# Relative attention: sums below the diagonal as a 64th bucket, and a new order of the steps

### What does this kernel compute?

```python
attn = q @ k.T + qL[bucket] + kL[bucket].T        # bucket = clip(j - i, -31, 31) + 31
attn = softmax(attn, axis=-1)
out = attn @ v
S = segment_sum(attn, bucket, 63)                 # per query: the sum of its probabilities in each bucket
out = out + S @ v_table
```

### What was edited?

The part below the diagonal within the diagonal block is no longer a product on TensorE. GpSimd masks the untransposed probabilities of that block, VectorE sums each row over 128 keys into column 0 of `bins`, and the existing transposes and the existing product with `bins_w` carry it, since row 0 of `bins_w` now holds the difference of the two ends. The transfer of the skewed buckets fills columns 1 to 63 only. `lower`, `v_step` and their semaphore are gone. The lists of steps are rearranged: `values` stands directly in front of `scores`, `s_neg` is made two units ahead, bias sums and norms move to other slots, and the transfers are reordered to match.

```diff
-LEAD = {..., "s_pos": 1, "s_neg": 1, ...}
+LEAD = {..., "s_pos": 1, "s_neg": 2, ...}
...
 RELATIVE_ORDER = [
-    ("scores", 0), ("o_T", 0), ("probs_T", 0), ("probs_T", 1), ("o_T", 1), ("y", 0), ("y_T", 0), ("values", 0), ("probs_T", 2), ("s_pos", 0), ("lower", 0), ("probs_T", 3), ("s_neg", 0),
-    ("scores", 1), ("band", 0), ("band", 1), ("probs_T", 4), ("probs_T", 5), ("g_pos", 0), ("values", 1), ("probs_T", 6), ("lower", 1), ("probs_T", 7), ("x_T", 0), ("y", 1), ("y_T", 1),
-    ("bins_T", 0), ("bins_T", 1), ("v", 0), ("x_T", 1),
-    ("scores", 2), ("probs_T", 8), ("probs_T", 9), ("values", 2), ("probs_T", 10), ("bins", 0), ("lower", 2), ("probs_T", 11), ("q", 0), ("out", 0), ("logits", 0),
-    ("scores", 3), ("probs_T", 12), ("probs_T", 13), ("g_low", 0), ("values", 3), ("probs_T", 14), ("g_up", 0), ("lower", 3), ("probs_T", 15), ("k", 0),
+    ("values", 0), ("scores", 0), ("x_T", 0), ("y", 0), ("probs_T", 0), ("probs_T", 1), ("g_low", 0), ("probs_T", 2), ("probs_T", 3), ("s_pos", 0),
+    ("values", 1), ("scores", 1), ("x_T", 1), ("y_T", 0), ("band", 0), ("band", 1), ("probs_T", 4), ("probs_T", 5), ("g_pos", 0),
+    ("probs_T", 6), ("probs_T", 7), ("g_up", 0), ("bins_T", 0), ("bins_T", 1), ("v", 0),
+    ("values", 2), ("scores", 2), ("o_T", 0), ("y", 1), ("y_T", 1), ("probs_T", 8), ("probs_T", 9), ("q", 0), ("probs_T", 10), ("probs_T", 11), ("bins", 0),
+    ("values", 3), ("scores", 3), ("o_T", 1), ("logits", 0), ("probs_T", 12), ("probs_T", 13), ("k", 0), ("out", 0), ("probs_T", 14), ("probs_T", 15), ("s_neg", 0),
 ]
...
 RELATIVE_VECTOR_ORDER = [
-    ("max", 0), ("max", 1), ("in_norm", 0), ("y", 0), ("s_pos", 0), ("probs_T", 3), ("s_neg", 0),
-    ("max", 2), ("max", 3), ("probs_T", 6), ("probs_T", 7), ("o", 0), ("y", 1), ("v", 0), ("y_stats", 0),
-    ("max", 4), ("max", 5), ("x", 0), ("bins", 0), ("probs_T", 11), ("out", 0), ("y_norm", 0), ("logits", 0),
-    ("max", 6), ("max", 7), ("g_up", 0), ("in_stats", 0), ("gate_end", 0), ("probs_T", 15),
+    ("max", 0), ("y", 0), ("max", 1), ("probs_T", 3), ("s_pos", 0), ("below", 0),
+    ("max", 2), ("max", 3), ("probs_T", 6), ("probs_T", 7), ("g_up", 0), ("o", 0), ("below", 1), ("v", 0), ("x", 0), ("x", 1),
+    ("max", 4), ("y", 1), ("max", 5), ("probs_T", 11), ("bins", 0), ("below", 2), ("in_stats", 0), ("y_stats", 0),
+    ("max", 6), ("logits", 0), ("max", 7), ("out", 0), ("probs_T", 15), ("s_neg", 0), ("below", 3), ("in_norm", 0), ("y_norm", 0), ("gate_end", 0),
 ]
...
-                skewed = bass.AP(src.tensor, src.offset, [[W4 + 1, P], [WIN, HG], [1, XB]])
-                sp.dma_start(bins[:, g % 2, t, :, :], skewed).then_inc(bins_in[t % 2], 16)
+                skewed = bass.AP(src.tensor, src.offset + 1, [[W4 + 1, P], [WIN, HG], [1, XB - 1]])
+                sp.dma_start(bins[:, g % 2, t, :, 1:XB], skewed).then_inc(bins_in[t % 2], 16)
...
-            def lower(b, g, t):
-                pe.wait_ge(masked, tile_number(b, g, t) + 1)
-                for h in range(HG):
-                    last = nc.tensor.matmul(ps_o[32 * h:32 * h + 32, t * P:(t + 1) * P], v_step[:, g, h, :], below[:, t % 2, h, :],
-                                            start=False, stop=True, skip_group_check=True)
-                last.then_inc(lowered, 1)
...
             def mask(b, g, t):
                 n = tile_number(b, g, t)
-                wait_copied(pool, b, g, "probs_T", range(HG * t, HG * t + HG))
+                hold(pool, exped, HG * n + HG, held)
                 if not (isinstance(n, int) and n < 2):
-                    pool.wait_ge(lowered, n - 1)
-                nc.gpsimd.tensor_tensor(below[:, t % 2, :, :], probT[:, t % 2, :, t * P:(t + 1) * P],
-                                        upper[:, :].unsqueeze(1).to_broadcast([P, HG, P]), ALU.mult).then_inc(masked, 1)
+                    pool.wait_ge(belowed, n - 1)
+                nc.gpsimd.tensor_tensor(below[:, t % 2, :, :], prob[:, t % 2, :, 32 + t * P:32 + (t + 1) * P],
+                                        under[:, :].unsqueeze(1).to_broadcast([P, HG, P]), ALU.mult).then_inc(masked, 1)
...
+            def under_sum(b, g, t):
+                dve.wait_ge(masked, tile_number(b, g, t) + 1)
+                nc.vector.reduce_sum(bins[:, g % 2, t, :, 0:1], below[:, t % 2, :, :], AX.X).then_inc(belowed, 1)
```

More of the change, by code:

```diff
@@ L1549, in _ @@
             rounds(nc.vector, first)
-LEAD = {"q": 3, "k": 3, "v": 2, "g_pos": 2, "g_low": 2, "g_up": 2, "s_pos": 1, "s_neg": 1, "band": 1, "bins_T": -1, "bins": -1, "out": -1,
+LEAD = {"q": 3, "k": 3, "v": 2, "g_pos": 2, "g_low": 2, "g_up": 2, "s_pos": 1, "s_neg": 2, "band": 1, "bins_T": -1, "bins": -1, "out": -1,
         "x_T": 3, "o_T": -5, "y": -6, "y_T": -7, "logits": -7}
@@ L1555 @@
 WHOLE = ("q", "v", "k", "g_pos", "g_low", "g_up", "s_neg", "s_pos", "bins", "x_T", "o_T", "y", "y_T", "logits")
-ROUND_AT = {"x": 1, "in_stats": 0, "in_norm": 1, "in_pow": 0, "x_T": 1, "with_bias": 0, "o_T": 1, "y": 2, "y_stats": 2, "y_pow": 2, "y_norm": 2,
+ROUND_AT = {"x": 1, "in_stats": 0, "in_norm": 0, "in_pow": 0, "x_T": 1, "with_bias": 0, "o_T": 1, "y": 2, "y_stats": 2, "y_pow": 2, "y_norm": 2,
             "y_T": 3, "logits": 3, "gate_exp": 3, "gate_end": 3}
@@ L1564 @@
     ("q", 0, 0), ("k", 0, 0), ("g_pos", 0, 0), ("g_low", 0, 0), ("g_up", 0, 0), ("q", 1, 0), ("k", 1, 0), ("v", 0, 0),
-    ("s_pos", 0, 0), ("s_neg", 0, 0), ("band", 0, 0), ("band", 0, 1), ("g_pos", 1, 0), ("g_low", 1, 0), ("g_up", 1, 0),
-    ("q", 2, 0), ("k", 2, 0),
+    ("s_neg", 0, 0), ("s_pos", 0, 0), ("band", 0, 0), ("band", 0, 1), ("g_low", 1, 0), ("g_up", 1, 0), ("g_pos", 1, 0),
+    ("q", 2, 0), ("k", 2, 0), ("s_neg", 1, 0),
 ]
 RELATIVE_ORDER = [
-    ("scores", 0), ("o_T", 0), ("probs_T", 0), ("probs_T", 1), ("o_T", 1), ("y", 0), ("y_T", 0), ("values", 0), ("probs_T", 2), ("s_pos", 0), ("lower", 0), ("probs_T", 3), ("s_neg", 0),
@@ L1576 @@
 ]
 RELATIVE_SCALAR_ORDER = [
[L1578 to L1581, removed]
+    ("x_T", 0), ("probs_T", 0), ("probs_T", 1), ("g_low", 0), ("exp", 0), ("exp", 1), ("probs_T", 2), ("x", 0),
@@ L1582 @@
+    ("x_T", 1), ("y_T", 0), ("band", 0), ("band", 1), ("probs_T", 4), ("probs_T", 5), ("g_pos", 0), ("exp", 2), ("exp", 3), ("x", 1), ("bins_T", 0), ("bins_T", 1),
+    ("o_T", 0), ("y_T", 1), ("probs_T", 8), ("probs_T", 9), ("exp", 4), ("q", 0), ("exp", 5), ("probs_T", 10),
+    ("o_T", 1), ("probs_T", 12), ("probs_T", 13), ("exp", 6), ("k", 0), ("exp", 7), ("probs_T", 14), ("gate_exp", 0),
 ]
 RELATIVE_VECTOR_ORDER = [
-    ("max", 0), ("max", 1), ("in_norm", 0), ("y", 0), ("s_pos", 0), ("probs_T", 3), ("s_neg", 0),
@@ L1621, in has_step @@
         return 0 <= u + LEAD[kind] < NG * B
-    lag = {"probs_T": 1, "mask": 1, "values": 2, "lower": 2, "home": 1}.get(kind)
+    lag = {"probs_T": 1, "mask": 1, "below": 1, "values": 2, "home": 1}.get(kind)
     tile = {"probs_T": k // HG}.get(kind, k)
@@ L1630, in relative_steps @@
     return [step for step in order if has_step(b, g, *step)]
-PAST_STEPS = [("probs_T", h) for h in range(HG)] + [("values", 0), ("lower", 0), ("values", 1), ("lower", 1), ("bins_T", 0), ("bins_T", 1), ("bins", 0), ("out", 0),
+PAST_STEPS = [("probs_T", h) for h in range(HG)] + [("values", 0), ("values", 1), ("bins_T", 0), ("bins_T", 1), ("bins", 0), ("out", 0),
               ("o_T", 0), ("o_T", 1), ("y", 0), ("y", 1), ("y_T", 0), ("y_T", 1), ("logits", 0)]
@@ L1696, in relative_stage @@
         ident = s.sb("ident", [P, P])
-        upper = s.sb("upper", [P, P])
+        under = s.sb("under", [P, P])
         iota = s.sb("iota", [P, P])
@@ L1703, in relative_stage @@
         vbase = s.sb("vbase", [P, 2, C])
-        v_step = s.sb("v_step", [P, NG, HG, 32])
         scale = s.sb("scale", [P, 4])
@@ L1810, in relative_stage @@
         valued = s.sem("valued")
-        lowered = s.sem("lowered")
+        belowed = s.sem("belowed")
         prob_out = [s.sem(f"prob_out{i}") for i in range(2)]
@@ L1815, in relative_stage @@
         first_loads = ((ident, const["ident"]), (whole_table, table_d), (rows, rows_d), (whole_base, base_d))
-        small_loads = ((upper, const["upper"]), (iota, const["iota"]), (number, const["token"]), (scale, const["row_scale"]),
+        small_loads = ((under, const["lower"]), (iota, const["iota"]), (number, const["token"]), (scale, const["row_scale"]),
                        (bins_w, bins_d), (bins_b, bins_base_d), (vbase, vbase_d))
@@ L1981, in unit @@
                     load_again(b - 1)
-                if has_step(b, g, "band", 0):
-                    bias_back(*unit_after(b, g, 1), 0)
+                if has_step(b, g, "in_stats", 0):
+                    load_x(b + 1)
                 home(b, g, 0)
@@ L1988, in unit @@
                 if has_step(b, g, "g_pos", 0):
-                    bias_out(*unit_after(b, g, 2), 1)
+                    for i in (1, 0):
+                        bias_out(*unit_after(b, g, 2), i)
                 home(b, g, 2)
                 if has_step(b, g, "g_pos", 0):
```

(78 more changed lines are left out.)

### Where does the old version spend its time?

The page is one execution under the profiler, slowest core; times in us unless marked ns, Lnnn a source line. Parts: engine busy times, 40 slices in busy tenths (PEclk is TensorE's granted clock), DMA queues, the critical chain, the costliest instruction groups (busy, mean ns, idle before and its releaser), DMA issues. The chain is left out here.

```text
span 3794.8 us, 92024 instructions
## 1 busy us (share of the span) xinstructions
PE 3512.8 (93%) x32996; PEld 2689.0 (71%) x32996; DVE 2414.5 (64%) x5317; ACT 1809.0 (48%) x3730; POOL 1208.3 (32%) x1135
## 2 busy tenths in 40 slices
PE   6999999999998889999995999999999798999998
PEld 3666666666665678888884777667767687888887
DVE  3676766766665666676653666666666576666664
ACT  1665665666664334444442555545545333444443
POOL 0222222222222262332421433333334344233332
PEclk9999999999999899999997999999999899999999
DMA  4565565565563324443422000000000213343441
GB/s 156 162 174 162 163 179 161 159 182 159 162 174 116 131 73 137 120 117 104 125 63 80 17 21 20 20 18 18 21 18 19 95 67 112 111 122 105 116 120 30
DMA packets 348611, 389.79 MB, mean 103 GB/s; under 512 B 155313, under 2 KB 292145, under 8 KB 334769
## 3 DMA queue, kind: packets, MB, share of 16 engines
q1 hardware_dynamic: 323634, 350.92, 30.0%
q0 software_dynamic: 24576, 33.57, 5.1%
HBM read 246.70 MB, written 137.69 MB: 101 GB/s over the span
## 5 line engine op out<-in xcount | busy, mean ns | idle before, releaser
L2324 POOL TENSOR_TENSOR a_below<-a_probT,a_upper 128x512 f32<-128x512 f32 x128 | 164.2, 1283 | 741.1 <-DVE a_probT L2524 549.8
L1420 POOL TENSOR_TENSOR b_prob<-b_prob,b_rinv 128x512 f32<-128x512 f32 (+1 forms) x256 | 237.8, 933 | 379.4 <-DVE b_rinv L1481 379.3
L2259 ACT ACTIVATE a_prob<-a_ps_s,a_low 128x512 f32<-128x512 f32 x512 | 318.3, 691 | 55.1 <-DVE a_low L2544 53.9
L2108 PE MATMUL a_ps_p<-a_ident,a_prob 128*128 128x128 f32 x2048 | 314.9, 287 | 13.2 <-ACT a_band L2236 9.0
L2544 DVE TENSOR_REDUCE a_low<-a_ps_s 128x2 f32<-128x1024 f32 x256 | 313.5, 1225 | 8.8
L1358 ACT ACTIVATE b_prob<-b_score,b_low 128x256 f32<-128x256 f32 (+1 forms) x512 | 241.6, 474 | 123.5 <-DVE b_low L1476 121.6
L2108 PEld LDWEIGHTS a_ps_p<-a_ident,a_prob 128*128 128x128 f32 x2048 | 221.7, 143 | 101.6 <-issue 75.3
L197 ACT ACTIVATE g_gelu<-g_ps_g 128x512 f32<-128x512 f32 x160 | 95.7, 598 | 380.9 <-PE g_ps_u L171 380.9
L197 ACT ACTIVATE f_gelu<-f_ps_g 128x512 f32<-128x512 f32 x160 | 95.7, 598 | 379.5 <-PE f_ps_u L171 379.5
L2232 ACT COPY a_probT<-a_ps_p 128x512 f32<-128x512 f32 x352 | 195.0, 590 | 170.6 <-PE a_ps_p L2108 170.0
L213 DVE TENSOR_TENSOR g_raw<-g_gelu,g_ps_u 128x512 f32<-128x512 f32 x160 | 110.0, 688 | 203.8 <-ACT g_gelu L197 191.5
(11 more groups left out here) (409 smaller groups left out, 10237.9 us busy)
## 6 DMA issues: line engine op xcount, KB each, us to landing
a_win<-band SPq DMA_DIRECT2D x128, 384.0 KB, 5.1
prob<-a_prob SPq DMA_DIRECT2D x128, 384.0 KB, 3.9
shift<-a_gbias SPq DMA_DIRECT2D x64, 256.0 KB, 2.1
a_shifted<-shift SPq DMA_DIRECT2D x256, 64.0 KB, 2.1
a_bins<-prob SPq DMA_DIRECT2D x128, 128.0 KB, 3.7
f_gT<-in_WgT SPq DMA_DIRECT2D x16, 1024.0 KB
f_uT<-in_WuT SPq DMA_DIRECT2D x16, 1024.0 KB
f_dT<-in_WdT SPq DMA_DIRECT2D x16, 1024.0 KB, 4.8
```

The lines of the kernel that those rows point to most:

```text
L1420: nc.gpsimd.tensor_tensor(part, part, by_row, ALU.mult).then_inc(divided, 1)
L2108: last = nc.tensor.transpose(bank[:, c * P:(c + 1) * P], prob[:, t % 2, h, 32 + c * P:32 + (c + 1) * P], ident[:, :])
L2259: nc.scalar.activation(prob[:, t % 2, h, 32:32 + T], ps_s[pair][:, r, :], ACT.Exp, bias=low[:, h:h + 1]).then_inc(exped, 1)
L2324: nc.gpsimd.tensor_tensor(below[:, t % 2, :, :], probT[:, t % 2, :, t * P:(t + 1) * P], upper[:, :].unsqueeze(1).to_broadcast([P, HG, P]), ...
```

### How long did it take before?

| what | value |
|---|---|
| median of 3 runs | 3787.42 us |
| the three runs | 3792.72, 3787.42, 3783.01 us |
| span of the profiled execution | 3794.8 us |
| TensorE busy (share of the span) | 3512.8 us (93%) |
| VectorE busy | 2414.5 us (64%) |
| ScalarE busy | 1809.0 us (48%) |
| GpSimd busy | 1208.3 us (32%) |

### What happened to the run time?

Change in run time: +1.4%.

The change made the kernel slower: 3838.74 us (median of 4 runs, 3832.29 to 3851.97) against 3789.57 us (median of 4 runs, 3783.01 to 3792.72). The ratio is 1.014, with a 95% interval of 1.0115 to 1.0165. The span of the profiled execution went from 3794.8 to 3842.3 us.

A forecast was written before the change was run, and what follows sets the result against it. The prediction took TensorE, with its steps in fixed order, to set the pace of the relative-attention stage. From 3787.4 us it took off 50 for the product and added 1, giving 3738 us, range 3712 to 3768.

The forecast's parts named there:

- TensorE's idle time should hardly change: Relative-attention stage: TensorE's idle time, 12.5 of 300 us, hardly changes as values fill the wait; at most 2 us added.
- A tile gives back between 0.36 and 0.46 us; I take 50 us: TensorE, relative-attention stage: dropping the masked product saves 46 to 59 us over 128 tiles, taken as 50.
- The sum should take about 0.62 us, 80 us in all, and VectorE stays behind TensorE.: VectorE, relative-attention stage: one 128x512 sum per tile, 80 us in all, takes VectorE from 67% to about 75%.
- The way to slower that the prediction named: Scores loop: the 0.62 us sum falls in on every tile, 79 us against 50 saved, giving 3817 us; slower 0.10.

### Why was the prediction wrong?

It forecast 3738 us, range 3712 to 3768; the kernel took 3838.74 us.

**The main cause.** In the changed kernel `values` stands directly in front of the scores, and it needs four copies of transposed probabilities, the third of which stands behind the second pair of exponentials in ScalarE's list in three of the four sections of a unit (one section per tile). So scores, two maxima, the second pair of exponentials, a copy, `values` and the next scores ran one after the other, and TensorE sat idle 95 us ahead of `values` until that copy. The copy had stood behind these exponentials before the change too; new is that the next scores have to wait for it. With only these three copies put ahead of the second pair of exponentials, and `values` left in front of the scores, the kernel took 3793.64 us, 0.9998 of the kernel before, instead of 1.014. With `values` put back behind the first two transposes of each section, ScalarE's list unchanged, it took 3803.56 us (1.003), and the scores themselves then waited 56.4 us for exponentials. Taking the wait away thus brings back the time of before and not the forecast saving, which is a second step that failed.

**"TensorE's idle time should hardly change": this is the step that failed first.** In the stage it went from 106 to 222 us. The prediction added at most 2 us for it: `values` would fill the wait for the exponentials ahead of the scores. It had looked at what runs in front of the scores, but not at what `values` itself waits for, nor at where that copy stands in ScalarE's list. The Trainium skill says in "PSUM — Partial Sum Buffer", section "Engine vs sequencer instructions", that the queues of ScalarE and VectorE are strictly first in, first out, and that matmuls start and complete in program order. The trace agrees: the next step on TensorE began at 634.99 us, behind the transposes that the copy reads, and the copy began at 637.12, after four exponentials.

**"A tile gives back between 0.36 and 0.46 us; I take 50 us": this term failed too.** The work did leave TensorE: 54.5 us of the product are gone, and the 2048 transposes take 280.4 us where they took 314.9, now that more of them stand in a row. But freed work is not freed time. With the bucket alone (mask, sum and shorter transfer, without the product) and all lists of steps otherwise as before, TensorE had 54.3 us less work in the stage and 38.5 us more idle time. The stage ended only 15.8 us earlier, the layers behind it took 7.8 us longer, and the kernel took 3791.2 us, 0.9999 of before. TensorE's waits for VectorE to empty the one PSUM bank that all fills (projections, bias products and others) share rose from 24.5 to 59.2 us. The product had stood between fills of that bank, and the waits came where it had stood; 72 of the 90 are 0.2 to 0.6 us long, where the product's step had held TensorE for 0.36 us. With the sum cut to one key they stayed at 57.4 us, so the sum's time did not bring them. That the product had covered them is argued from their places; no run put other work there. The Trainium skill's "Perfetto Trace Analysis", section "Matmuls", advises that independent matmul groups rotate through different PSUM banks, so that emptying one overlaps the next group's matmuls. The waits behind the one bank agree with it; no run here gave the fills a second one.

**"The sum should take about 0.62 us, 80 us in all, and VectorE stays behind TensorE."** It took 0.678 us and 86.7 us in all, a little more than estimated, and this part held: with the sum cut to one key the changed kernel still took 3831.86 us. The way to slower that the prediction named, the sum in the loop from scores to scores at 3817 us, had the right loop and the wrong member: the copy and `values` lengthened it, not the sum.

**What was left out.** The prediction counted nothing for the layers behind the stage. In the profiles they took 9.7 us longer, with unchanged code.

What stays open: with `values` moved alone in the old lists the kernel lost 76.6 us, while `values` waited only 18.4 us for copies. The rest is spread over waits for banks and copies and was not taken apart. And with the three copies moved, TensorE has 80.5 us less work in the stage than before, but the stage ends only 12.9 us earlier; of its remaining waits, 35.7 us are for the step on VectorE that scales the output (`a_o`) and 35.2 us are still ahead of `values`.

### What carries over to other kernels?

A step that is moved ahead of the start of a loop must have all its inputs early, so look up every producer's place in the list of its own engine, not only the gap that the step is to fill. Work on a saturated engine may be covering a wait; before counting its removal as a saving, read which release the next step on the same bank needs and when it comes. A first check is to change one producer's place alone: here three swaps in ScalarE's list took the changed kernel from 1.014 of the time before to 0.9998.

### What did the runs show of the hardware?

The window-attention layer comes later and has the same code in all eight kernels, yet from its first transposes of normed queries to the next layer it took 952.6 and 954.5 us in the two kernels with the product, and 958.5 to 963.2 us in the six with the bucket. In these six, and in neither of the two, ScalarE stopped four times, once per sequence in four successive sequences (120 to 122 us apart in the changed kernel), ahead of the same line's exponential and without anything that the profile shows it to wait for; these stops sum to 9.4 to 9.8 us. ScalarE's timeline of the kernel after:

```profile
2465.22 0.40 ACT L1358 ACTIVATE b_prob<-b_score,b_low 128x128 f32<-128x128 f32 x1 [2.29 <-issue]
...
2587.10 0.40 ACT L1358 ACTIVATE b_prob<-b_score,b_low 128x128 f32<-128x128 f32 x1 [2.47 <-issue]
```

One queue of instruction transfers carried 76 packets in this layer in all six (then MB and share of time), and 55 in the other two. Of the kernel after:

```profile
q14 instruction: 76, 0.62, 0.2%
```

That instructions arrived late because the code of the earlier stage had become shorter, and the loop stood elsewhere, fits these rows; no run moved the loop by itself, so it is not shown. The Trainium skill's "Runtime: NRT & Kernel Launch", section "Instruction fetch mechanics", says that engines refill their instruction memory in blocks of 16 KiB and that a taken branch whose target is outside the loaded pages stalls until it is fetched. The trace agrees in that the stops come at the distance of one sequence, which the layer handles in a loop; the same loop ran without such a stop in the kernel before.
